# Layer normalisation on ScalarE, groups 2 and 3 normalised before the first expert blocks, a re-ordered plan and other gather waits

### What does this kernel compute?

```python
sa, ca, ga, sb, cb, gb = (silu(c) @ wmod).reshape(8, 6, 1, 128)     # per layer; ga, gb clamped away from 0
h = layernorm(x) * (1 + ca) + sa
x = x + ga * attention(h)        # layer 0 normalises h once more, times gamma plus beta
h = layernorm(x) * (1 + cb) + sb
x = x + gb * moe(h)              # layer 0: layernorm(moe(h) + h) * ln_w + ln_b; layer 1: shared experts + moe
```

### Which lines change?

Each normalisation, (x - mean) * rstd, moves from VectorE to ScalarE, as `x * rstd + shift` with `shift = -mean * rstd` made on GpSimd (two more products there). VectorE's modulation is then two operations over the whole group. The f16 cast of the second modulation's result (`high_h`) also moves to ScalarE. Groups 2 and 3 of layer 0 have statistics and buffers of their own (parts of the space of later weights and of `yg`), so they no longer wait for the logits of groups 0 and 1, and most of their normalising is issued before the first block. The PLAN is written anew, with the transposes of chunks, the down products and the keeping of results placed in it one by one; before, they stood at fixed distances from their unit. A gather of layer 1 waited for the up product eleven units ahead of its block; now only those of layer 1's second half wait, for the one thirteen ahead.

```diff
-AHEAD = 11
+AHEAD = 13
...
-    (-4, 0, "b2_high, x_stats 0 0, late_rows, x_stats 0 1, x_rstd 0 0, gate_rows, late_sa, x_rstd 0 1, "
...
-            "next_weights 10, split_hi 11, x_gblb 0 0, x_stats 0 2, gather 0 0 0, split_hi 12, "
-            "x_gblb 0 1, x_rstd 0 2, x_stats 0 3, split_hi 13, gather 0 0 1, modulate_tok 0 2"),
-    (-2, 0, "x_rstd 0 3, gather 0 0 2, h_stats 0 2, gather 0 0 3, modulate_tok 0 3, h_rstd 0 2, gather 0 0 4, "
-            "normalise 0 2"),
-    (-2, 3, "h_stats 0 3"),
...
+        "h_rstd 0 1, x_stats 0 3, x_rstd 0 2, normalise 0 1, turn_hn 0 0, low_b2, late_ca, turned_hn 0 0, "
+        "turn_hn 0 1, gate_copy 1, x_rstd 0 3, x_hat 0 2, keys 0 0, gate_sign 1, values 0 0, turned_hn 0 1, "
...
+        "logits 0 1, route_top 0 0, h_rstd 0 3, split_hi 6, route_tanh 0 0, split_hi 7, normalise 0 3, "
+        "route_weights 0 0, rank 0 0, split_lo 5, x_rows 0 0, x_rows 0 1, split_lo 6, place 0 0, load_eid_act 0 0, "
+        "split_lo 7, invert 0 0, load_eid 0 0, indices 0 0, x_gblb 0 0, next_weights 5, gather 0 0 0, "
+        "next_weights 6, next_weights 7, next_rows 0, x_gblb 0 1, turn_hn 0 2, gather 0 0 1, turn_hn 0 3, "
+        "turned_hn 0 2, gather 0 0 2, turned_hn 0 3, turn_x 0 0 0, keys 0 2, turned_x 0 0 0, split_hi 8, "
...
+        h_tok += [yg[:, p, 0, :, :] for p in range(2)]
+        hn += [yg[:, p, 1, :, :] for p in range(2)]
...
+        def home(l, g):
+            return g if l == 0 else g % 2
...
+            def normed(o, src, p):
+                for t in range(TT):
+                    last = S.activation(o[:, t, :], src[:, t, :], ACT.Identity, bias=shift[p][:, t:t + 1], scale=rstd[p][:, t:t + 1])
+                return last
+
+            def x_hat(l, g):
+                act.wait_ge(sem("x_rstd"), nth(l, g))
+                if g >= 2:
+                    act.wait_ge(sem("mod_cols"), 1)
+                normed(h_tok[g], X[:, tiles(g), :], g).then_inc(sem("x_hat"), 1)
+
+            def normalise(l, g):
+                n = home(l, g)
+                act.wait_ge(sem("x_rstd" if l else "h_rstd"), nth(l, g))
+                normed(hn[n], X[:, tiles(g), :] if l else h_tok[n], n).then_inc(sem("hn"), 1)
+
+            def x2_hat(l, g):
+                act.wait_ge(sem("x2_rstd"), nth(l, g))
+                normed(hn[g % 2], X[:, tiles(g), :], g % 2).then_inc(sem("x2_hat"), 1)
...
+            def z_hat(l, g):
+                z = yg[:, g % 2, 0, :, :]
+                act.wait_ge(sem("z_rstd"), nth(l, g))
+                normed(z, z, g % 2).then_inc(sem("z_hat"), 1)
...
             def x_stats(l, g):
-                if l or g >= 2:
+                if l:
                     dve.wait_ge(sem("logits"), nth(l, g) - 2)
-                if l:
...
-            def modulate(l, g, o, scale, shift, done):
-                p = g % 2
-                for t in range(TT):
-                    last = V.scalar_tensor_tensor(out=o[:, t:t + 1, :], in0=X[:, g * TT + t:g * TT + t + 1, :],
-                                                  scalar=mv[p][:, t, 0:1], in1=row(l, g, scale, t),
-                                                  op0=ALU.subtract, op1=ALU.mult)
-                link(last)
-                for t in range(TT):
-                    last = V.scalar_tensor_tensor(out=o[:, t:t + 1, :], in0=o[:, t:t + 1, :], scalar=rstd[p][:, t:t + 1],
-                                                  in1=row(l, g, shift, t), op0=ALU.mult, op1=ALU.add)
-                last.then_inc(sem(done), 1)
+                stats(lambda t: X[:, g * TT + t, :], home(l, g), "x_mv")
+
+            def modulate(l, g, h, scale, shift, done):
+                h = by_batch(h)
+                link(V.tensor_tensor(h, h, rowg(l, g, scale), ALU.mult))
+                V.tensor_tensor(h, h, rowg(l, g, shift), ALU.add).then_inc(sem(done), 1)
...
-            def normalise(l, g):
-                p = g % 2
-                if l:
-                    dve.wait_ge(sem("x_rstd"), nth(l, g))
-                else:
-                    dve.wait_ge(sem("h_rstd"), nth(l, g))
-                for t in range(TT):
-                    src = X[:, g * TT + t, :] if l else h_tok[p][:, t, :]
-                    last = V.tensor_scalar(hn[p][:, t, :], src, mv[p][:, t, 0:1], rstd[p][:, t:t + 1], ALU.subtract, ALU.mult)
-                last.then_inc(sem("hn"), 1)
...
             def modulate2(l, g):
                 p = g % 2
-                dve.wait_ge(sem("x2_rstd"), nth(l, g))
+                dve.wait_ge(sem("x2_hat"), nth(l, g))
                 dve.wait_ge(rows_sem(l, g), 16)
-                modulate(l, g, hn[p], "cb1", "sb", "h2_tok")
...
-                link(V.tensor_copy(hi, hn[p][:, :, :]))
-                V.tensor_tensor(lo, hn[p][:, :, :], hi, ALU.subtract).then_inc(sem("h2_split"), 1)
+                V.tensor_tensor(lo, hn[g % 2][:, :, :], hi, ALU.subtract).then_inc(sem("h2_split"), 1)
...
-                    dve.wait_ge(sem("z_rstd"), nth(l, g))
+                    dve.wait_ge(sem("z_hat"), nth(l, g))
                     dve.wait_ge(sem("x_gblb"), nth(l, g))
-                    for t in range(TT):
-                        last = V.scalar_tensor_tensor(out=z[:, t:t + 1, :], in0=z[:, t:t + 1, :], scalar=mv[p][:, t, 0:1],
-                                                      in1=row(l, g, "gblw", t), op0=ALU.subtract, op1=ALU.mult)
-                    link(last)
-                    for t in range(TT):
-                        last = V.scalar_tensor_tensor(out=X[:, g * TT + t, :], in0=z[:, t, :], scalar=rstd[p][:, t:t + 1],
-                                                      in1=X[:, g * TT + t, :], op0=ALU.mult, op1=ALU.add)
-                    last.then_inc(sem("x_ffn"), 1)
+                    link(V.tensor_tensor(by_batch(z), by_batch(z), rowg(l, g, "gblw"), ALU.mult))
+                    V.tensor_tensor(X[:, tiles(g), :], z, X[:, tiles(g), :], ALU.add).then_inc(sem("x_ffn"), 1)
...
-                        p = g % 2
+                        p = home(l, g) if name in "xh" else g % 2
                         pool.wait_ge(sem(name + "_mv"), nth(l, g))
+                        O.tensor_tensor(shift[p][:, :], mv[p][:, :, 0], minus1[:, :], ALU.mult).then_inc(sem("pool_chain"), 1)
+                        chain[0] += 1
                         link(O.tensor_tensor(veps[p][:, :], mv[p][:, :, 1], eps[:, which, :], ALU.add))
-                        O.tensor_tensor(rstd[p][:, :], veps[p][:, :], neghalf[:, :], ALU.pow).then_inc(sem(name + "_rstd"), 1)
+                        link(O.tensor_tensor(rstd[p][:, :], veps[p][:, :], neghalf[:, :], ALU.pow))
+                        O.tensor_tensor(shift[p][:, :], shift[p][:, :], rstd[p][:, :], ALU.mult).then_inc(sem(name + "_rstd"), 1)
...
-                if l:
+                if l and h:
                     pool.wait_ge(sem("up"), unit_of(l, h, i) - AHEAD)
```

More of the change, by code:

```diff
@@ L362, in build @@
         rstd = [sb(f"rstd{p}", [P, TT]) for p in range(2)]
+        shift = [sb(f"shift{p}", [P, TT]) for p in range(2)]
+        minus1 = sb("minus1", [P, TT])
         hn = [sb(f"hn{p}", [P, TT, D]) for p in range(2)]
@@ L438, in build @@
         h16 = [flat(bufc[p], 3 * T, [T], F16) for p in range(2)]
+        own = 11 * TT
+        st6 += [flat(w1_free, D + n * own, [TT, 6]) for n in range(2)]
+        mv += [flat(w1_free, D + n * own + 6 * TT, [TT, 2]) for n in range(2)]
+        veps += [flat(w1_free, D + n * own + 8 * TT, [TT]) for n in range(2)]
+        rstd += [flat(w1_free, D + n * own + 9 * TT, [TT]) for n in range(2)]
+        shift += [flat(w1_free, D + n * own + 10 * TT, [TT]) for n in range(2)]
+        h_tok += [yg[:, p, 0, :, :] for p in range(2)]
+        hn += [yg[:, p, 1, :, :] for p in range(2)]
         qT = [flat(bufq[p], 0, [T]) for p in range(2)]
@@ L561, in do, with unit_call @@
                     steps[name](*args)
+            def unit_call(name, u):
+                kind = "_" + units[u][0] if name == "down" else ""
+                do(name + kind, u, *units[u][1:])
             plan = {}
-            for u, place, calls in PLAN:
-                plan[(u, place)] = [(name, *map(int, args)) for name, *args in (c.split() for c in calls.split(", "))]
-            def at(u, place):
-                for call in plan.get((u, place), ()):
-                    do(*call)
-            do("setup")
-            last = len(units)
-            for u in range(min(u for u, _ in plan), max(u for u, _ in plan) + 1):
-                if 0 <= u + 2 < last and units[u + 2][0] == "block" and starts_chunk(units[u + 2][3]):
-                    do("turn_x", *units[u + 2][1:])
-                    do("turned_x", *units[u + 2][1:])
-                at(u, 0)
-                if 0 <= u < last:
+            for u, calls in PLAN:
+                plan[u] = [(name, *map(int, args)) for name, *args in (c.split() for c in calls.split(", "))]
+            do("setup")
+            for u in range(min(plan), max(plan) + 1):
+                if 0 <= u < len(units):
```

(124 more changed lines are left out.)

### Where does the old version spend its time?

The page is one execution under the profiler, slowest core; times in us unless marked ns, Lnnn a source line. Parts: engine busy times, 40 slices in busy tenths (PEclk is TensorE's granted clock), DMA queues, the critical chain, the costliest instruction groups (busy, mean ns, idle before and its releaser), DMA issues.

```text
span 488.2 us, 9865 instructions
## 1 busy us (share of the span) xinstructions
PE 358.0 (73%) x2994; PEld 289.0 (59%) x2994; DVE 254.4 (52%) x965; ACT 203.7 (42%) x565; POOL 224.5 (46%) x259
## 2 busy tenths in 40 slices
PE   5384406986886559769999787998685869869860
PEld 3153304886875448538996344887685638758640
DVE  4999897758381139323487884339561204121113
ACT  3143214733342205435964445575332335524430
POOL 8202048637365578723155466143535463554350
PEclk9788555989798759979999998999779889997995
DMA  8844363411451141120002312000211042121004
GB/s 247 303 159 129 110 225 119 147 30 34 74 178 45 34 137 33 45 23 23 6 19 83 108 18 46 12 28 13 41 66 39 28 131 72 39 45 34 23 33 134
DMA packets 18896, 37.97 MB, mean 78 GB/s; under 512 B 4520, under 2 KB 5000, under 8 KB 18848
## 3 DMA queue, kind: packets, MB, share of 16 engines
q1 hardware_dynamic: 12960, 25.18, 15.5%
q0 software_dynamic: 5888, 12.16, 10.6%
HBM read 28.08 MB, written 9.25 MB: 76 GB/s over the span
## 4 chain that ended last, share of the span: by engine, by line
PE 46%; DVE 18%; issue 11%; another core or an unknown queue 9%; POOL 5%; ACT 5%; DMA 4%; ACTq 1%; POOLq 0%; SPq 0%; DVEq 0%
PE pY L698 16%; PE pH L698 14%; PE pA L698 11%; POOL ytok L1623 3%; ACT g L1110 2%; PE pT L912 2%; DVE st L1147 2%; DMA yg<-ytok 1%; PE pA L702 1%; DVE ysb L1499 1%; DVE w L1226 1%; DVE bufq L1447 1%; DMA ytok<-ysb,y_at 1%; POOL xrow L1615 1%
## 5 line engine op out<-in xcount | busy, mean ns | idle before, releaser
L1110 ACT ACTIVATE g<-pH,vecs 128x128 f32<-128x128 f32 x368 | 104.4, 374 | 152.2 <-PE pH L698 72.6
L1623 POOL DMA_INDIRECT ytok<-ysb,y_at x92 | 93.3, 1014 | 127.4 <-DVE ysb L1499 104.7
L1615 POOL DMA_INDIRECT xrow<-xtok,x_at x92 | 92.0, 1000 | 81.6 <-DVE x_at L1473 28.5
L698 PE MATMUL pY<-w,g 128*128 x736 | 112.0, 298 | 12.5 <-DVE ysb L1499 6.5
L698 PEld LDWEIGHTS pY<-w,g 128*128 128x128 f32 x736 | 99.9, 207 | 18.4 <-issue 14.9
L698 PE MATMUL pH<-xsT,w 128*128 128x128 f16 x1104 | 91.2, 236 | 14.4 <-issue 13.2
L698 PEld LDWEIGHTS pH<-xsT,w 128*128 x1104 | 77.2, 107 | 24.2 <-issue 21.4
L1499 DVE TENSOR_SCALAR ysb<-pY,wt 128x128 f32<-128x128 f32 x92 | 26.3, 344 | 84.8 <-PE pY L698 49.9
L912 PE MATMUL pT<-ident,xrow 128*128 128x128 f16 x184 | 17.2, 240 | 25.6 <-DMA xrow<-xtok,x_at 25.6
L1118 ACT ACTIVATE g<-pH,vecs 128x512 f32<-128x512 f32 x32 | 22.1, 691 | 30.2 <-PE pH L698 19.8
L912 PEld LDWEIGHTS pT<-ident,xrow 128*128 128x128 f16 x184 | 13.4, 109 | 29.7 <-DMA xrow<-xtok,x_at 27.2
(11 more groups left out here) (213 smaller groups left out, 546.6 us busy)
## 6 DMA issues: line engine op xcount, KB each, us to landing
stage<-in_w SPq DMA_DIRECT2D x18, 256.0 KB
w<-in_w SPq DMA_DIRECT2D x18, 256.0 KB, 6.3
yg<-ytok SPq DMA_DIRECT2D x16, 256.0 KB
rows<-rows_dram SPq DMA_DIRECT2D x2, 1536.0 KB, 8.2
rows<-rows_dram SPq DMA_DIRECT2D x2, 1280.0 KB, 7.1
xtok<-hrow SPq DMA_DIRECT2D x8, 260.0 KB, 2.7
xrow<-xtok,x_at POOLq DMA_INDIRECT x92
ytok<-ysb,y_at POOLq DMA_INDIRECT x92
```

The source lines that it names most:

```text
L698: return nc.tensor.matmul(o, w, x, start=start, stop=stop)
L1110: last = S.activation(tc(g32[:, u % GR, :], c), tc(pH[u % 2], c), ACT.Gelu, bias=vecs[:, bass.ds(e * FC + b1(l * NE, c), 1)], scale=1.0 / ...
L1615: O.indirect_dma_start(out=xrow[:, ck % 2 * CH + PLACE[i], :], out_offset=None, in_=xtok[l][h], in_offset=bass.IndirectOffsetOnAxis(ap=x_a ...
L1623: O.indirect_dma_start(out=ytok[l][h], out_offset=bass.IndirectOffsetOnAxis(ap=y_at[:, h, i:i + 1], axis=0), in_=ysb[:, ck % 2 * CH + PLAC ...
```

### How fast was the old version?

| | |
|---|---|
| median of 3 runs | 490.97 us (486.62 to 491.39) |
| the profiled execution | 490.02 us, span 488.2 us |
| granted TensorE clock, mean | 0.864 of full |
| busy in the span | PE 358.0 us (73%), DVE 254.4 (52%), POOL 224.5 (46%), ACT 203.7 (42%) |
| chain that ended last | PE 46%, DVE 18%, issue 11%, another core or an unknown queue 9%, POOL 5%, ACT 5%, DMA 4% |

### What was predicted before the run?

The prediction took VectorE to set the pace where the change acts first, from 40 to 80 us. It summed 491 - 6 - 4 - 5 + 4 to about 480 us, 468 to 491 in 8 of 10 cases.

### What happened to the run time?

Slower: a run takes 3.5% more time than it did.

| | before | after |
|---|---|---|
| median | 492.34 us (486.62 to 497.47, 10 runs) | 510.51 us (502.49 to 514.59, 10 runs) |
| ratio | | 1.035, 95% interval 1.026 to 1.043 |
| the profiled execution, and its span | 490.02, 488.2 us | 510.7, 508.9 us |
| granted TensorE clock, mean | 0.864 of full | 0.872 |

The account below looks back on a forecast made before the run.

Parts of the forecast that it names:

- VectorE sets the pace from 40 to 80 us, and 8.5 us of work before routing go against some 7 that come: Layer 0 before routing: VectorE, busy 37.05 of 40.00 us, is relieved; first token indices come within 2 us of before.
- Blocks and attention of groups 2 and 3 start 5 us earlier, the second routing 5 to 7 us earlier: Layer 0 after the first indices: groups 2 and 3, normalised beforehand, let blocks, attention and second-half routing start earlier.
- The sum 491 - 6 - 4 - 5 + 4: Whole kernel: the forecast's gains and added latencies taken together, giving about 480 us.
- The longer normalisation costs 3 to 5 us: Layer 0's output and layer 1's attention: each normalisation waited for is 0.5 to 1 us longer, 3 to 5 us altogether.
- The freer gather waits and the re-ordered plan recover 3 to 5 us: TensorE's idle time: gather waits of thirteen units instead of eleven and the re-ordered plan perhaps recover 3 to 5 us.
- The strongest way to the other side: Every half's turn: ScalarE normalisations before block activations stall TensorE some 3 us more each; 498 us, no chance of its own.

### Why was the prediction wrong?

The prediction was 480 us (468 to 491), faster with a chance of 0.72; measured were 510.5 us, 3.5% slower.

The main cause is the order of the steps, with the gather waits, in the last part of the plan, from nine units before layer 1's second half on (a unit is a block or a shared slice, 124 in all). In the profiled executions the stretch from the last token indices to the last kept chunk takes 120.8 us instead of 103.3; that is 17.5 of the 20.7 us lost in all, though nothing in it was moved to ScalarE. With the old order and gather waits there, and all else as changed, the stretch takes 102.7 us and the kernel 494.0, beside 487.1 of the kernel before on that chip: 6.9 us slower, where the full change is 18.2 us slower. By medians the end is thus some 11 us of the loss, by the stretch 18. (The ratio of that kernel, 1.027 within 1.010 to 1.045, is too wide to tell it from the full change's 1.035; the medians and the stretch do.)

In that end the loss sits mostly in two places. Five units around the load of the combined rows (90 to 95) take 21.8 us instead of 11.2. The freer gather waits have a part in it: in the old order they alone bring these units from 11.2 to 16.6 us, and from 12.9 to 16.5 with the changed middle; what does the rest is open. Units 102 to 106 take 14.0 us instead of 9.1. There, by the traces, the keeping of a chunk waits for the scatter of the half's first block, which the new plan has behind twenty gathers instead of sixteen (keep at 441.5 us, scatter issued at 438.9, VectorE idle for 15.70 us before it); no run moves that scatter alone. A third part is shown by itself: down products issued three units behind their up product, with three buffers, cost 10 us in that otherwise old end (504.7 us, before 488.2), with activations waiting 27.5 us for them. They cost it from unit 82 to 90 and from 110 to 123, where the changed kernel is only 1.5 and 3.7 us slower than the kernel before; and put back to two behind in the new end, they leave it at 507.5 us (before 488.2).

Point by point:

- "VectorE sets the pace from 40 to 80 us, and 8.5 us of work before routing go against some 7 that come": right in kind. VectorE's busy time there fell from 37.05 to 29.61 us. The first indices came at 69.6 us instead of 65.9, not within 2 us; with ScalarE normalisation in the old plan alone they come at 69 us too. What VectorE gave up, the longer way over GpSimd and ScalarE took back: its passes were priced at 0.38 us and take 0.48.
- "Blocks and attention of groups 2 and 3 start 5 us earlier, the second routing 5 to 7 us earlier": this failed too. The first block's up product ends at 82.1 us instead of 79.1, the 13th block's at 130.5 instead of 130.6. The second indices come 3.3 us earlier (141.2 us instead of 144.5), but the new plan has them three units earlier, and what was left out before them follows behind: from the first to the fourth indices both kernels take 302.8 us. The sum 491 - 6 - 4 - 5 + 4 moreover takes off 5 us for the early start and 6 us for the early routing, and the second is the first over again; if the 5 us stand for the shorter chain of groups 2 and 3 instead, the text has no number for it.
- "The longer normalisation costs 3 to 5 us": undersized. In the old plan it costs 14 us (504.7 us, before 490.8, ratio 1.030). The step was costed by the duration of the passes. A modulation of layer 1, from the end of its statistics, took 3.75 us before and takes 5.1 us now, 1.35 us more, somewhat over the 0.5 to 1 us of the text. What was left out is the queue: the passes stand among the block activations. In the old plan with ScalarE normalising, the 24 normalisations start 41.4 us in all after their shift is ready, up to 7.1 us each, and TensorE and VectorE waited 19.5 and 17.7 us for them; TensorE's turning of normalised and modulated groups stood 33.5 us in all, 15.4 us in the kernel before. In the new plan this cost doesn't show: with VectorE normalising it is no faster (next point).
- "The freer gather waits and the re-ordered plan recover 3 to 5 us": this is the step that failed and made the result slower. It had no row behind it, and it had the wrong sign. The new plan with VectorE normalising as before takes 515.9 us (before 490.8). The gather waits by themselves, in the old plan, gave 498.0 us (before 490.8, ratio 1.018), not the gain of the text, though part of that difference lies ahead of the first gather that they touch.
- The strongest way to the other side was given as ScalarE's normalisations standing in front of block activations at each half's turn, 498 us. The cost is real in the old plan (14 us, with nothing of it in the last stretch). In the changed kernel the fourth indices come only 3.7 us late, and the first already came 3.7 us late. It has no part in the end, where most of the loss lies.

The diff could have told part of it. In the slot of unit 102 its plan has the scatter of the half's first block, behind the gather of the twentieth. And in the last units it has, for instance, "down 116" in the slot of unit 119, with a buffer of three for the activations: unit 119's activation needs the down product of unit 116, and TensorE's list has it behind unit 119's own up product.

How a modulation grew is read from the two timelines. Before, layer 1, group 0:

```profile
245.76 0.38 DVE L1150 BATCH_NORM_AGGREGATE mv<-st 128x2 f32<-128x6 f32 x4
246.22 0.20 POOL L1573 TENSOR_TENSOR veps<-mv,eps 128x4 f32<-128x4 f32 x1 [0.21 <-DVE mv L1150]
246.50 1.04 POOL L1574 TENSOR_TENSOR rstd<-veps,neghalf 128x4 f32<-128x4 f32 x1
...
247.57 1.14 DVE L1241 SCALAR_TENSOR_TENSOR hn<-X,mv,rows 128x128 f32<-128x128 f32 x4 [1.43 <-POOL rstd L1574]
...
248.75 1.14 DVE L1246 SCALAR_TENSOR_TENSOR hn<-hn,rstd,rows 128x128 f32<-128x128 f32 x4
```

After:

```profile
248.71 0.38 DVE L1122 BATCH_NORM_AGGREGATE mv<-st 128x2 f32<-128x6 f32 x4
...
249.60 1.04 POOL L1524 TENSOR_TENSOR rstd<-veps,neghalf 128x4 f32<-128x4 f32 x1
...
250.73 0.20 POOL L1525 TENSOR_TENSOR shift<-shift,rstd 128x4 f32<-128x4 f32 x1
250.96 1.65 ACT L964 ACTIVATE hn<-X,shift,rstd 128x128 f32<-128x128 f32 x4 [1.99 <-POOL shift L1525]
...
252.72 0.66 DVE L1217 TENSOR_TENSOR hn<-hn,rows 128x512 f32<-128x512 f32 x1
253.41 0.77 DVE L1218 TENSOR_TENSOR hn<-hn,rows 128x512 f32<-128x512 f32 x1
```

VectorE's 2.3 us became 1.5, and 1.65 us of ScalarE plus GpSimd's products and one more hand-over came in front of them.

### What carries over to other kernels?

In a pipeline over in-order queues, compare for every step the distance at which it is issued with the number of buffers that it frees: a consumer issued as many units behind as there are buffers makes each producer wait for it, and so does a store that frees a buffer and is queued behind loads that wait themselves. When a change rewrites a schedule, go through the new order stretch by stretch before giving it any gain, above all where nothing else was changed; a term with no row behind it must be able to have either sign. Compare two schedules at the same piece of work, not at an event that the new schedule has moved: an event can come earlier with nothing gained. And when work moves to a less busy engine, cost its place in that engine's queue, not its duration.

### What did the runs show of the hardware?

- TensorE's busy time for the same products grew with their order: 95.6 us in the last stretch of the changed kernel, at a mean granted clock of 0.87 of full, 86.3 us at 0.93 with the old end. The lower clock doesn't by itself account for it: with down products two behind in the new end it was 88.8 us for 714 products at 0.86.
- Around the 1 MB load of the combined rows ScalarE can stand still with everything that the profile shows done. In the old plan with freer gathers the up product ended at 398.9 us, the shared expert's down product behind it at 400.7, and the activation started at 403.8, 3.1 us later. Of its 6.60 us of idle time, put down to an unknown queue, these 3.1 us are unexplained. From 397 to 405 us data DMAs moved 174 GB/s and one instruction packet landed:

```profile
q1 hardware_dynamic: 576, 1.05, 38.9%
q0 software_dynamic: 160, 0.33, 16.3%
q14 instruction: 1, 0.01, 0.2%
```

  The kernel before idles 3.79 us at the same place, but there the activation starts 0.3 us after the shared down product. That ScalarE's next instructions came late behind the data is a guess that fits; no run here isolates it. By the Trainium skill, "Runtime: NRT & Kernel Launch", section "Instruction fetch mechanics", instructions come in blocks of 16 KiB over a DMA queue of the sequencer's own, and that is mostly hidden; the packet of 0.01 MB is about half such a block, one of 0.02 MB on another instruction queue of this trace (391 to 397 us) agrees with it, and whether the fetch was hidden here this trace can't tell.
- Executions of plans with the same early steps differ by 4 us at the 13th block. A single profile of this kernel can't carry a difference of that size there; the last stretch repeats within 1 us (102.7 to 103.6 us in three kernels with the old end, 120.0 and 120.8 us in two with the new).
